# Attention and quantised feed-forward: gate and up products made transposed, q and k projected whole, stacks copied without a DRAM scratch

**Profiler page.** How to read it: one execution, slowest core, us unless ns; L and a number is a source line. 1 busy time by engine, 2 the same in 40 slices (tenths; PEclk the granted TensorE clock), 3 DMA queues, 4 the chain that set the end, 5 groups by cost and what they waited for, 6 DMA issues and landing times.

```text
span 1592.1 us, 26317 instructions
## 1 busy us (share of the span) xinstructions
PE 1484.6 (93%) x8550; PEld 670.3 (42%) x8674; DVE 1291.4 (81%) x2299; ACT 1122.7 (71%) x1841; POOL 860.7 (54%) x651
## 2 busy tenths in 40 slices
PE   2688999999999999999999999999999999999984
PEld 1222444443444444444444444444444444444433
DVE  2768888888888888888888888888888888888751
ACT  4567777777777777777777777777777778777662
POOL 3114555566555556655555566555556665555464
PEclk7589999999999999999999999999999999999997
DMA  9731234433233343332234333233333332233000
GB/s 320 183 79 45 63 81 87 87 61 87 61 70 77 81 87 87 60 78 63 67 80 88 87 62 85 64 72 72 81 87 87 61 81 60 68 66 74 14 7 14
DMA packets 61638, 124.67 MB, mean 78 GB/s; under 512 B 10688, under 2 KB 35648, under 8 KB 54336
## 3 DMA queue, kind: packets, MB, share of 16 engines
q1 hardware_dynamic: 58288, 110.41, 31.9%
q10 hardware_dynamic: 3216, 12.58, 2.1%
HBM read 89.13 MB, written 33.55 MB: 77 GB/s over the span
## 4 chain that ended last, share of the span: by engine, by line
PE 83%; DVE 7%; POOL 3%; DMA 2%; issue 2%; ACT 2%; SPq 0%; POOLq 0%; DVEq 0%; ACTq 0%
PE pv L491 15%; PE s L476 15%; PE s L446 14%; PE ring L521 13%; PE ring L566 6%; PE ring L418 6%; PE ring L542 4%; PE ring L532 3%; PE ring L500 2%; PE ring L553 2%; DVE maxima L1025 2%; PE ring L434 2%; DVE h_res L1056 2%; DVE st L1058 1%; DMA scratch<-parts 1%
## 5 line engine op out<-in xcount | busy, mean ns | idle before, releaser
L1025 DVE TENSOR_REDUCE maxima<-s 128x1 bf16<-128x512 f32 x1024 | 666.0, 682 | 129.3 <-PE s L446 126.9
L718 ACT ACTIVATE region<-s 128x512 f32<-128x512 f32 x1024 | 573.2, 598 | 161.6 <-PE s L476 151.5
L1259 POOL TENSOR_TENSOR region<-region 128x512 f32<-128x512 f32 x192 | 253.7, 1321 | 370.7 <-DVE region L1105 360.4
L446 PE MATMUL s<-region 96*128 96x512 bf16 x1024 | 388.6, 391 | 23.8 <-DMA region<-scratch 15.8
L476 PE MATMUL s<-region 97*128 97x512 bf16 x1024 | 368.2, 385 | 4.5 <-ACT region L718 2.4
L491 PE MATMUL pv<-region,v_ext 128*32 128x512 f32 x2048 | 267.9, 607 | 0.0
L1260 POOL TENSOR_TENSOR region<-region 128x512 f32<-128x512 f32 x192 | 245.7, 1279 | 0.0
L476 PEld LDWEIGHTS s<-region 97*128 97x128 bf16 x1024 | 99.5, 98 | 230.4 <-ACT region L718 157.7
L446 PEld LDWEIGHTS s<-region 96*128 96x128 bf16 x1024 | 100.3, 98 | 199.6 <-DVE maxima L1025 94.7
L734 ACT ACTIVATE region<-ring 128x512 f32<-128x512 f32 x128 | 76.2, 595 | 110.5 <-PE ring L532 110.5
L1257 POOL TENSOR_TENSOR region<-region 128x1024 f32<-128x1024 f32 x64 | 151.1, 2362 | 0.1
(11 more groups left out here) (101 smaller groups left out, 1767.8 us busy)
## 6 DMA issues: line engine op xcount, KB each, us to landing
region<-scratch SPq DMA_DIRECT2D x256, 128.0 KB, 4.2
scratch<-parts SPq DMA_DIRECT2D x192, 128.0 KB, 2.4
region<-scratch SPq DMA_DIRECT2D x64, 256.0 KB, 5.2
x_in<-in_x SPq DMA_DIRECT2D x32, 256.0 KB, 2.6
c_in<-in_ctx SPq DMA_DIRECT2D x32, 256.0 KB, 3.2
x_res<-in_x SPq DMA_DIRECT2D x32, 256.0 KB, 3.5
out<-o_sb SPq DMA_DIRECT2D x32, 256.0 KB, 3.3
region<-in_wg_t ACTq DMA_DIRECT2D x1, 2048.0 KB, 9.5
```

Source lines behind the costliest of these rows:

```text
L446: pe.matmul(s1[p][:, :], q_stack[k][0:STACK, h, 128 * c:128 * (c + 1)], k_stack[k][0:STACK, h, :], start=True, stop=True).then_inc(s1_full ...
L718: act.activation(probs[:, n % 8, :], s2[n % 2][:, :], ACT.Exp, scale=SCALE).then_inc(exp_done, 1)
L1025: dve.reduce_max(maxima[:, c, h:h + 1], s1[p][:, :], AXX).then_inc(s1_max[p], 1)
L1259: pool.tensor_tensor(o[:, :, 0, :], a[:, :, 0, :], a[:, :, 1, :], ALU.add)
```

**Starting point.**

| | before |
|---|---|
| time, median of 3 | 1592.96 us (1591.46 to 1593.44) |
| profiled execution, its time | 1593.99 us |
| profiled execution, its span | 1592.1 us |
| granted TensorE clock, mean share | 0.969 |
| TensorE busy | 1484.6 us (93%) |
| VectorE busy | 1291.4 us (81%) |
| ScalarE busy | 1122.7 us (71%) |
| GpSimd busy | 860.7 us (54%) |
| DMA moved | 124.67 MB, mean 78 GB/s |
| HBM written | 33.55 MB |

**Task.**

```python
# x: (32, 128, 512) f32, ctx: (32, 128, 512) f32; one sequence is 128 rows x 512
def attn(x, c):                       # rows are channels, 8 heads of 16, columns are positions
    q, k, v = Wq @ x + bq, Wk @ c + bk, Wv @ c + bv
    q, k = rope(q, 8), rope(k, 8)     # first 8 of 16 channels of a head: y*cos + turned(y)*sin
    p = softmax(q.T @ k / 4)          # per head, 512 x 512
    return Wo @ (v @ p.T) + bo

def ffn(x):                           # a token is one of the 128 rows
    g = act_quant(x) @ ternary(w_gate).T          # 512 -> 2048
    u = act_quant(x) @ ternary(w_up).T
    z = silu(g) * u
    return act_quant(fwht(z)) @ ternary(w_down).T # Hadamard transform over the 2048, 2048 -> 512

x = x + attn(layernorm(x), ctx)
x = x + ffn(layernorm(x))
```

**Change tried.**

- The gate and up products swap their operands: the weights' 128x128 blocks become the stationary side and the transposed tokens (128 columns) the moving one, so a bank is made by 16 matmuls of 128 columns in place of 4 of 512, and z comes out with the inner dimension on the partitions. The four transposes of z per sequence and their copies by ScalarE are gone.
- The factor of a token now differs along the columns. It is spread over the partitions by one small f32 matmul with a diagonal (`gate_rows`), copied by ScalarE, and multiplied onto the gate bank by VectorE (`half_gates`). GpSimd multiplies the halves (`gate_product`, four per sequence).
- q and k are each projected by one matmul of 128x128 by 512, in place of three projections (rope, turn, pass) that each took two matmuls with 64 columns of weights. The turned halves are got by multiplying with sin first and moving 32 rows by two DMAs (`shift`); GpSimd adds them (`turn`).
- The stacks are filled by 12 direct DMAs from `parts`; the DRAM scratch goes.
- The weighted sums use 17 columns of weights per head in place of 32, in the same four groups of 32 rows.
- ScalarE takes the rounding constant off y (`whole_y`, to bf16), and VectorE clips in bf16.
- The order of work on all engines is laid anew.

```diff
-RING = {"down": 4, "zT0": 3, "v": 0, "zT1": 3, "wo": 2, "y0": 3, "zT2": 3, "y1": 3, "mT": 1, "zT3": 3, "y2": 3,
-        "y3": 3, "xqT": 2, "gate0": 2, "up0": 2, "gate1": 2, "up1": 2, "gate2": 2, "up2": 2, "gate3": 2, "up3": 2,
-        "rope": -1, "turn": -1, "pass": -1, "yT0": 3, "yT1": 3}
+RING = {"up3": 3, "down": 4, "yT1": 4, "wo": 2, "v": 0, "y0": 3, "mT": 1, "y1": 3, "y2": 3, "y3": 3, "hg": 2,
+        "xqT": 2, "gate0": 2, "up0": 2, "gate1": 2, "up1": 2, "gate2": 2, "q": -1, "k": -1, "up2": 2, "gate3": 2,
+        "yT0": 3}
...
+                for w, (terms, dst) in enumerate(((Q_TERMS, q_stack[k]), (K_TERMS, k_stack[k]))):
+                    for r in range(len(terms)):
+                        if terms[r] == part:
+                            sp.dma_start(dst[DH * r:DH * (r + 1), :, :], parts[:, part, w, :]).then_inc(stacked, 16)
...
+                for i in range(SHIFTS):
+                    src = i ^ 1
+                    sp.dma_start(rope_c[32 * i:32 * (i + 1), :, :], rope_b[32 * src:32 * (src + 1), :, :]) \
+                      .then_inc(shifted, 16)
...
-                for w, src in enumerate((xn[:, :], c_in[:, k, :])):
-                    last = pe.matmul(bank(name)[64 * w:64 * (w + 1), :], proj_w[name][:, 64 * w:64 * (w + 1)], src,
-                                     start=True, stop=True)
-                end(name, last)
...
+                end(name, pe.matmul(bank(name)[:, :], proj_w[name], src, start=True, stop=True))
...
-                    last = pe.matmul(pv[32 * i:32 * (i + 1), :], v_ext[b % 2][:, c, 4 * g + i, :],
+                    last = pe.matmul(pv[32 * i:32 * i + DH + 1, :], v_ext[b % 2][:, c, 4 * g + i, :],
                                      probs[:, (4 * u + i) % 8, :], start=(c == 0), stop=(c == KC - 1))
...
+                end("hg", pe.matmul(bank("hg")[:, 0:128], ones[:, :], gate_diag[:, :], start=True, stop=True))
...
-                for c in range(HC):
-                    last = pe.matmul(bank(f"{name}{j}")[:, :], xqT[:, c, :], w[:, c, 512 * j:512 * (j + 1)],
-                                     start=(c == 0), stop=(c == HC - 1))
+                for i in range(4):
+                    o = 512 * j + 128 * i
+                    for c in range(HC):
+                        last = pe.matmul(bank(f"{name}{j}")[:, 128 * i:128 * (i + 1)], w[:, c, o:o + 128], xqT[:, c, :],
+                                         start=(c == 0), stop=(c == HC - 1), skip_group_check=True)
...
-                for c in range(4):
-                    o = 512 * j + 128 * c
-                    last = pe.transpose(bank(f"zT{j}")[:, 128 * c:128 * (c + 1)], z[:, o:o + 128], eye[:, :])
-                end(f"zT{j}", last)
...
+                dve.scalar_tensor_tensor(rope_b[0:64, w, :], bank(name)[0:64, :], proj_b[name][0:64, :], sin_s[0:64, :],
+                                         ALU.add, ALU.mult).then_inc(sin_done, 1)
...
+                free(name, dve.scalar_tensor_tensor(rope_a[:, w, :], bank(name)[:, :], proj_b[name], cos_s,
+                                                    ALU.add, ALU.mult))
...
-                dve.tensor_tensor(rope_a[:, 0, :], rope_a[:, 0, :], rope_b[:, 0, :], ALU.add).then_inc(turned, 1)
...
+                free(f"gate{j}", dve.tensor_tensor(cut(z[:, 512 * j:512 * (j + 1)]), cut(bank(f"gate{j}")[:, :]),
+                                                   half_gate[:, :].unsqueeze(1).to_broadcast([128, 4, 128]), ALU.mult))
...
+                t = th[:, j % 2, :]
+                free(f"up{j}", dve.scalar_tensor_tensor(t, t, 1.0, bank(f"up{j}")[:, :], ALU.add, ALU.mult))
...
+                half = yq[:, 1024 * j:1024 * (j + 1)]
+                dve.tensor_scalar(half, half, 127.0, None, ALU.min).then_inc(yq_done, 1)
...
+                zj = z[:, 512 * j:512 * (j + 1)]
+                pool.tensor_tensor(zj, zj, th[:, j % 2, :], ALU.mult).then_inc(glu_done, 1)
...
+                pool.tensor_tensor(rope_a[0:64, :, :], rope_a[0:64, :, :], rope_c[0:64, :, :], ALU.add).then_inc(turned, 1)
```

More of the change, by code:

```diff
@@ L216, in layer @@
         var1_done, rstd1_done, xn_done = sem("var1_done"), sem("rstd1_done"), sem("xn_done")
-        turned, passed = sem("turned"), sem("passed")
+        sin_done, shifted, turned = sem("sin_done"), sem("shifted"), sem("turned")
         part1, rest_done, part2, part3 = sem("part1"), sem("rest_done"), sem("part2"), sem("part3")
-        written, stacked = [sem(f"written{i}") for i in range(3)], sem("stacked")
+        stacked = sem("stacked")
         s1_full, s1_max = [sem(f"s1_full{i}") for i in range(2)], [sem(f"s1_max{i}") for i in range(2)]
@@ L304, in write_part @@
                 if part == 0:
-                    wait(sp, stacked, 16 * READS * b)
+                    wait(sp, s2_full, 32 * (b - 2))
                     sp.nop(nofuse=True)
[L308 to L312, removed]
+                    if b == 2:
+                        sp.wait_ge(third_ones_set, 1)
+                        sp.nop(nofuse=True)
@@ L314, in read_part, with shift @@
+                for w, (terms, dst) in enumerate(((Q_TERMS, q_stack[k]), (K_TERMS, k_stack[k]))):
+                    for r in range(len(terms)):
+                        if terms[r] == part:
+                            sp.dma_start(dst[DH * r:DH * (r + 1), :, :], parts[:, part, w, :]).then_inc(stacked, 16)
+            def shift(b):
                 if not live(b):
                     return
[L316 to L333, removed]
@@ L334, in read_part @@
-                for dst, lo, src in rows:
-                    sp.dma_start(dst[lo:lo + src.shape[0], :, :], src).then_inc(stacked, 16)
+                sp.wait_ge(sin_done, 2 * (b + 1))
+                sp.nop(nofuse=True)
+                wait(sp, part3, b)
+                sp.nop(nofuse=True)
+                for i in range(SHIFTS):
+                    src = i ^ 1
+                    sp.dma_start(rope_c[32 * i:32 * (i + 1), :, :], rope_b[32 * src:32 * (src + 1), :, :]) \
+                      .then_inc(shifted, 16)
@@ L356, in load @@
                 sp.nop(nofuse=True)
-                for name in ("rope", "turn", "pass", "v"):
+                for name in ("k", "v"):
                     full(sp, name, b - 2)
@@ L363, in step @@
             def step(t):
-                store(t - 4)
+                load(t + 2)
+                stack_max(t - 1)
                 load_late_consts(t + 1)
                 load_residual(t - 1)
-                write_part(t + 1, 0)
-                write_part(t + 1, 1)
+                shift(t + 1)
+                store(t - 4)
                 load_consts(t + 3)
[L370 to L375, removed]
+                stack_part(t + 1, 0)
+                stack_part(t + 1, 1)
+                stack_part(t + 1, 2)
             for t in range(FIRST, LAST):
@@ L570, in step @@
             def step(t):
+                gate_up(t - 3, "up", 3)
+                scores(t - 2, 16)
+                scores(t - 2, 17)
+                score_max(t - 1, 16)
+                score_max(t - 1, 17)
+                weigh(t - 2, 3)
+                scores(t - 2, 18)
+                score_max(t - 1, 18)
+                score_max(t - 1, 19)
+                scores(t - 2, 19)
                 scores(t - 2, 20)
-                score_max(t - 1, 14)
+                score_max(t - 1, 20)
@@ L738, in tanh @@
                     return
-                moved(act, f"up{(j + 2) % 4}", b if j >= 2 else b - 1)
-                full(act, f"gate{j}", b)
-                act.activation(th[:, j % 2, :], bank(f"gate{j}")[:, :], ACT.Tanh,
-                               scale=half_gate[:, b % 2:b % 2 + 1]).then_inc(tanh_done, 1)
+                wait(act, glu_done, 4 * b + j - 1)
+                moved(act, f"gate{j}", b)
+                act.activation(th[:, j % 2, :], z[:, 512 * j:512 * (j + 1)], ACT.Tanh).then_inc(tanh_done, 1)
             def round_y(b, j):
@@ L749, in round_y, with whole_y @@
                 act.activation(half, half, ACT.Copy, bias=ROUND, scale=sc3[:, b % 2, 3:4]).then_inc(rounded, 1)
+            def whole_y(b, j):
+                if not live(b):
+                    return
+                full(act, f"yT{j}", b - 1)
+                if b == 0:
+                    act.wait_ge(ternary, UPTO[3])
+                act.wait_ge(rounded, 2 * b + j + 1)
+                act.activation(yq[:, 1024 * j:1024 * (j + 1)], ys[:, 1024 * j:1024 * (j + 1)], ACT.Copy, bias=-ROUND) \
+                   .then_inc(whole, 1)
             def y_out(b, j):
@@ L753, in y_out @@
                     return
-                wait(act, yq_done, 2 * (b - 1) + j // 2 + 1)
+                wait(act, whole, 2 * (b - 1) + j // 2 + 1)
                 if b == 0:
@@ L828, in step @@
             def step(t):
-                sign_piece(t, 0, 1)
+                load_weights(t + 3, 0, 0)
+                exps(t - 2, 24)
+                abs_piece(t, 0, 3)
+                abs_piece(t - 1, 1, 2)
+                exps(t - 2, 25)
```

(117 more changed lines are left out.)

453 lines of the change are left out of this document (182 added, 271 removed).

**Outcome.** Run time went down by 3.8%.

The kernel after takes 1532.03 us (median of 4, 1530.9 to 1533.5) against 1592.87 us before: a ratio of 0.9619, 95% interval 0.9607 to 0.9631, 61 us less.

What follows compares the result with a forecast made beforehand. The prediction took TensorE to bound the kernel: net about 2.0 us less per sequence over some 33 sequences, 66 us, gives 1527 us; with 10 us allowed for new waits it forecast 1537 us, range 1510 to 1576.

Steps and rivals of the forecast that it cites:

- TensorE bounds the kernel: Whole kernel before: TensorE sets the time, being busy 983 of 1000 us between 300 and 1300 us.
- Nearly all that TensorE sheds should show in the time: Whole kernel: work removed from TensorE, net about 2.0 us per sequence, should appear almost fully as shorter time.
- Transposes 1.8 us less: TensorE, per sequence: four groups of z transposes at 0.44 us are removed, 1.8 us.
- Projections 0.8 us less: TensorE, per sequence: three paired projections, 2.73 us, give way to two whole ones at about 0.95 each.
- Factor 0.3 us more: TensorE, per sequence: the added matmul that spreads the token's factor costs about 0.3 us.
- Gate and up 0.3 us more: TensorE, gate and up: sixteen weight loads make a bank 0.90 us against 0.86; 0.3 us more over eight banks.
- 45.5 us per sequence, coming to 43.5: Period of one sequence: 45.5 us before, from 44 runs of a twice-per-sequence line in 1000 us; 43.5 after.
- 33 sequences' worth: Whole run: the saving per sequence counts over some 33 sequences, 66 us in all.
- New waits of 0.3 us per sequence: Allowance for fuller VectorE and GpSimd, with gate products ahead of Hadamard steps: 0.3 us per sequence, 10 us.
- VectorE at 91%, with cheaper clips: VectorE: two more passes at 0.75 us, one addition less and cheaper clips; it fills 91% of the shorter period.
- The copies halve the stacks' traffic: Filling of the stacks: direct copies halve their traffic, and this is not on the path.
- The strongest slower way: Weighted sums: head groups' four matmuls no longer run together, 3.4 us against 0.99, about 2150 us; chance of slower 0.10.

**Why the prediction was right in time, and where its reasoning missed.**

The main cause of the 61 us: TensorE sheds 2.3 us of work per sequence net, and the new order has other products to put where the shed transposes stood. With the transposes and a third projection put back, the new kernel took 1598.23 us against 1532.03, so with about the old load its order is no faster than the old one. With the transposes taken out of the old kernel and its order kept, that took 1595.01 us against 1593, no gain; with one group of four down products (and one addition of VectorE) moved as well, 1577.92 us. For the transposes, worth 48 us in the new kernel, load and order gain only together. The projections, of which 0.86 us put back into the new kernel cost 22 us, weren't taken out of the old one.

Point by point:

- *TensorE bounds the kernel*, as it was busy 983 of 1000 us. Right of the new kernel: 1.76 us of transposes put back cost 1.49 us per sequence, 0.86 us of projection 0.70. Of the old one it didn't hold in the stretch where the transposes stood.
- *Nearly all that TensorE sheds should show in the time.* This step failed as a reason. It was read from a busy share of 98%. In the old kernel the transposes were filler in a stretch of 10.66 us, set by a chain from the last weighted sums over the softmax division, the output product, the layer norm and the quantisation to the transposition of the quantised x. Taking them out left 1.83 us of waits in it, a stretch of 10.65 us, and 1595.01 us in all. That the forecast time came out rests on the new order, which the prediction didn't weigh at all: twelve of the sixteen down products, in place of four, stand in this stretch in the new kernel. It is as long as before (10.72 us) with waits of 0.25 us and less, and the rest of the step is 2.34 us shorter.
- *Transposes 1.8 us less.* Right as a load. *Projections 0.8 us less:* 1.01, since a whole projection takes 0.86 us and not 0.95. *Factor 0.3 us more:* 0.22. *Gate and up 0.3 us more:* 0.90 against 0.86 us a bank, and with the old form put back 3.5 us in all. *Weighted sums unchanged:* 0.98 us for four heads. The sum of the loads is 2.3 us, forecast 2.0.
- *45.5 us per sequence, coming to 43.5.* The old period was 45.83 us; counting whole sequences in 1000 us had made it too short by 0.3, and the smaller saving made up for it. The new one is 43.55.
- *33 sequences' worth.* 31 distances, 60.7 us less in all. 27 of them are steady ones of 2.28 us; the first of the new kernel is 3.1 us longer than before (49.6 against 46.5), the head 4.7 us shorter, the tail 3.0 longer. The forecast of 66 us, less 10 for new waits, ended 5 us from the 61 measured partly by luck: too many sequences (33 for 31) and a loss to waits that didn't come made up for a saving per sequence that was put too small.
- *New waits of 0.3 us per sequence.* They are there and no net loss: the old 0.40 us for the maxima went, and in the new kernel stand 0.2 us for the transposed x and others of 0.25 us and less.
- *VectorE at 91%, with cheaper clips.* It is at 94%. The clips didn't get cheaper: 1.17 us in the mean, against 0.68. Still, VectorE doesn't set the period: two more passes of 0.68 us over x on it, 1.37 us of work, cost 0.20 us per sequence in the steady state.
- *GpSimd 34 us.* 33.9. *ScalarE about 1 us less.* 1.2 (33.5 to 32.3). *The copies halve the stacks' traffic:* they cut it by a third, by the counts and sizes of transfers in the two profiles, from 75.5 to 50.3 MB. *Copies not on the path:* HBM writes fell from 33.55 to 8.39 MB, and of 1000 us TensorE waited 0.5 for transfers in the new kernel.
- *The strongest slower way*, weighted sums of 17 columns that no longer run beside each other, didn't happen: four f32 products of 512 columns with 17 columns of weights take 0.98 us, one whole f32 projection 0.86. The Trainium skill, "TensorEngine Tiling (Array Packing)", section "Tiling Modes", lists four tiles side by side for tiles of 32 columns, and the trace agrees.

Open: how far the old kernel could come with a well-fitted order at its shed load (a first attempt, which put three groups of down products into the stretch and moved the products of v, took 1615.06 us); whether the projections' saving would have shown in the old order (where 0.87 us of down products taken out of the same part of the step made it only 0.34 us shorter); what moving one group gives while the transposes are still there; and what the direct stack copies are worth by themselves, which wasn't tried.

**What to carry to other kernels.**

An engine that is 98% busy can still be filling a chain of other engines: before removing work from it, look what stands between the last and the first step of each chain, and what else the order could put there. Test removed work in both directions, out of the old kernel and back into the new one; one direction alone would have given 0 or 48 us for the same transposes. Take a period from the distance of one instruction's starts, not from a count in a window.

**What the runs showed of the hardware that was not expected.**

The clip of y, now bf16 in place on VectorE, comes in two lengths. Groups of the kernel after, 300 to 1300 us (mean ns after the busy time), and two of its executions in the timelines of VectorE and GpSimd:

```profile
L1128 DVE TENSOR_SCALAR y_last<-y_last 128x1024 bf16<-128x1024 bf16 x46 | 54.0, 1174 | 0.0
```

```profile
712.92 0.40 DVE L1128 TENSOR_SCALAR y_last<-y_last 128x1024 bf16<-128x1024 bf16 x1
...
723.47 1.96 DVE L1128 TENSOR_SCALAR y_last<-y_last 128x1024 bf16<-128x1024 bf16 x1
```

```profile
712.65 1.81 POOL L1265 TENSOR_TENSOR region<-region 128x512 f32<-128x512 f32 x1
...
723.87 1.28 POOL L1266 TENSOR_TENSOR region<-region 128x512 f32<-128x512 f32 x1
```

Where the clip took 0.40 us, GpSimd's operation beside it took 1.81 us and not 1.28. Where it took 1.96, GpSimd's ran at their usual length, and the clip ended 0.3 us after the second of them. One of the two seems to wait for the other each time. The Trainium skill, "SBUF — State Buffer", section "SBUF: two separate sides", describes such a pair of ports, which VectorE's fast modes and GpSimd lock against each other for a whole instruction; the trace agrees in kind. By the same section of the Trainium skill the operation that starts first keeps the ports; in the trace the GpSimd operation of 1.81 us had started 0.27 us ahead of the short clip, and yet it was the one that got longer (spans on GpSimd are rough). No run here isolates it.

In the kernel before the clip (f32 to bf16, L1132) took 0.68 us, and an operation of GpSimd that started during it took 1.59 us in place of the usual 1.27:

```profile
733.34 0.69 DVE L1132 TENSOR_SCALAR y_last<-region 128x1024 bf16<-128x1024 f32 x1
```

```profile
733.57 1.59 POOL L1259 TENSOR_TENSOR region<-region 128x512 f32<-128x512 f32 x1 [11.21 <-DVE region L1105]
```

So a cheaper form of the clip was no gain here, with GpSimd 78% busy. Whether the form or its new place in the order made it longer isn't shown: the old clip started while GpSimd was idle, in all the executions between 500 and 1000 us.

A bf16 score tile takes 0.22 us in the chain of waits, but 0.32 behind the weighted sums. Behind a whole f32 projection (L413) it takes 0.22, so being behind f32 work isn't enough. The kernel after:

```profile
706.83 0.86 PE ring L413 x2
707.69 0.22 PE s L469
...
710.08 0.98 PE pv L484 x8
711.06 0.32 PE s L439
```

In the kernel before, it takes 0.32 us behind the projections in pairs of 64 columns of weights as well. The extra 0.1 us goes with f32 work that is split into groups of columns; no run isolates it.
